# Order of the last chunk in an embedding and MLP kernel: layers behind products, stores ahead of reads

### What is the reference?

```python
e = jnp.stack([tbl_0[ids[:, 0]], ..., tbl_26[ids[:, 26]]], axis=1)   # 2048 x 27 x 128
xactions = jnp.einsum('bfd,bgd->bfg', e, e)
z = xactions[:, _TRIL_I, _TRIL_J]                                    # 2048 x 351
h = jnp.concatenate([z, dense_ctx], axis=1)                          # 2048 x 367
h = jnp.maximum(h @ W_top1 + b_top1, 0.0)                            # 512
h = jnp.maximum(h @ W_top2 + b_top2, 0.0)                            # 256
y = h @ W_top3                                                       # 1
```

### What does the change do?

There are three parts. In the last chunk all layers of chunk 6 stand behind all products of chunk 7, and the last chunk's layers of its two tiles are interleaved. The stores of both last tiles are issued ahead of the reads of either, on the three queues that do them. At the start, VectorE builds the first table's one-hot sets ahead of narrowing the wide ids, and from then on each table's sets one table earlier; ScalarE stores the narrow ids later.

```diff
-STEPS_LAST = STEPS + [("last1", 0), ("last2", 0), ("last3", 0), ("last1", 1), ("last2", 1), ("last3", 1)]
+STEPS_LAST = SELECTS + [("turn1", 0)] + PRODUCTS[0:2] + [("turn1", 1)] + PRODUCTS[2:3] + [
+              ("turn1", 2)] + PRODUCTS[3:4] + [("turn1", 3), ("turn1", 4)] + PRODUCTS[4:] + [
+              ("layer1", 0), ("layer1", 1), ("layer2", 0), ("layer2", 1), ("layer3", 0),
+              ("last1", 0), ("last2", 0), ("last1", 1), ("last3", 0), ("last2", 1), ("last3", 1)]
...
             for j in range(TILES):
-                cols = slice(j * TILE, (j + 1) * TILE)
                 for c in range(KC):
                     if c != REST:
...
+            for j in range(TILES):
                 sp.wait_ge(z_by_act, BANKS // 2 * last + BANKS_TILE // 2 * (j + 1))
                 sp.wait_ge(z_by_dve, BANKS // 2 * last + BANKS_TILE // 2 * (j + 1))
                 store_last(sp, j, 0, z_last_stored[j])
                 store_last(sp, j, 1, z_last_stored[j])
+            for j in range(TILES):
                 sp.wait_ge(z_last_stored[j], 16 * (2 + j))
                 sp.wait_ge(z_last_by_pool[j], 16 * (2 - j))
                 load_last_spans(sp, j, 0, last_ready[j][0])
...
                 store_last(pool, j, 3, z_last_by_pool[j])
+            for j in range(TILES):
                 pool.wait_ge(z_last_stored[j], 16 * (2 + j))
                 pool.wait_ge(z_last_by_pool[j], 16 * (2 - j))
...
                             copy_z(act, copy, k, i, z_by_act)
+                        if not more and i == BANKS - 1:
+                            store_last_part()
...
                     if kind == "last1":
                         if i == 0:
-                            store_last_part()
                             load_last_part()
...
-                if i == 0:
+                if i == RAW_AHEAD - 1:
                     act.wait_ge(ids_narrowed, 1)
                     act.dma_start(ids16.rearrange("i (k s) -> (i k) s", s=CHUNK), ids_narrow[:]
                                   ).then_inc(ids16_stored, 16)
...
-            dve.wait_ge(ids_wide_loaded, 16)
-            dve.tensor_copy(ids_narrow[:], ids_wide[:]).then_inc(ids_narrowed, 1)
             dve.wait_ge(row_ids_made, N_SELECTED)
             dve.tensor_copy(ps_r[0:RP, 0:sum(BLOCKS)], row_id[:]).then_inc(row_ids_placed, 1)
             dve.wait_ge(row_ids_placed, 1)
+
+            for at in range(sets_through(0)):
+                make_one_hot(0, at)
             for i in range(N_SELECTED):
+                if i == 1:
+                    dve.wait_ge(ids_wide_loaded, 16)
+                    dve.tensor_copy(ids_narrow[:], ids_wide[:]).then_inc(ids_narrowed, 1)
                 for at in range(NS):
-                    if SETS[at][0] == i:
+                    if SETS[at][0] == i + 1:
                         make_one_hot(0, at)
```

More of the change, by code:

```diff
@@ L378, in _ @@
             for j in range(TILES):
-                cols = slice(j * TILE, (j + 1) * TILE)
                 for c in range(KC):
                     if c != REST:
-                        load_dense(sp, packed_last, cols, slice(last * CHUNK + j * TILE, last * CHUNK + (j + 1) * TILE),
-                                   c, last_ready[j][c])
+                        load_dense(sp, packed_last, slice(j * TILE, (j + 1) * TILE),
+                                   slice(last * CHUNK + j * TILE, last * CHUNK + (j + 1) * TILE), c, last_ready[j][c])
+            for j in range(TILES):
                 sp.wait_ge(z_by_act, BANKS // 2 * last + BANKS_TILE // 2 * (j + 1))
```

### Where does the old version spend its time?

One profiled execution on the slowest core, in us unless ns is written; L12 is line 12 of the kernel. 1 busy time (PEld: TensorE's weight loads), 2 busy tenths in 40 slices (PEclk: granted clock), 3 DMA queues, 4 the chain that ended last, 5 costly groups with the idle time before them and its releaser, 6 DMA issues.

```text
span 376.2 us, 10551 instructions
## 1 busy us (share of the span) xinstructions
PE 348.5 (93%) x4162; PEld 327.6 (87%) x4162; DVE 243.8 (65%) x253; ACT 133.9 (36%) x333; POOL 264.5 (70%) x296
## 2 busy tenths in 40 slices
PE   2968799999999999999999999999999999999676
PEld 2857689998999899998999899998999899998565
DVE  4999968963599328963599428963599428930212
ACT  7878433334141433324241333324141333314100
POOL 6777777777777777777777777777777777774130
PEclk9989999999999999999999999999999999999969
DMA  7999225433334324523333314433345324321330
GB/s 205 272 255 234 74 58 161 100 86 84 96 105 108 84 57 126 104 78 85 86 110 104 91 51 132 109 71 81 84 115 107 86 55 130 84 61 37 50 67 3
DMA packets 37834, 38.43 MB, mean 102 GB/s; under 512 B 20680, under 2 KB 30995, under 8 KB 37816
## 3 DMA queue, kind: packets, MB, share of 16 engines
q0 software_dynamic: 9056, 18.26, 18.2%
q1 hardware_dynamic: 18381, 14.92, 15.1%
q10 hardware_dynamic: 10379, 5.00, 6.8%
HBM read 32.56 MB, written 5.59 MB: 101 GB/s over the span
## 4 chain that ended last, share of the span: by engine, by line
POOL 53%; issue 19%; PE 18%; DMA 5%; ACT 2%; POOLq 1%; DVE 1%; ACTq 0%; SPq 0%
POOL gathered L419 53%; PE ps_s L459 3%; PE ps_s L457 3%; PE ps_m L500 3%; DMA gathered<-tbl_dram,ids_all 2%; PE ps_t L469 2%; PE ps_m L508 2%; PE ps_g L487 2%; DMA gathered<-tbl_dram,ids_now 1%; PE ps_t L538 1%; PE ps_s L555 1%; DMA z_last<-z 1%; DMA packed_last<-z_last 1%; ACT table_hi L621 1%; ACT ps_g L621 1%
## 5 line engine op out<-in xcount | busy, mean ns | idle before, releaser
L419 POOL DMA_INDIRECT gathered<-tbl_dram,ids_now x238 | 225.2, 946 | 72.6 <-issue 72.3
L769 DVE TENSOR_TENSOR one_hot<-ids_rep,ps_r 125x1280 fp32r<-125x1280 int16 (+1 forms) x160 | 200.7, 1320 | 6.0 <-PE ps_s L459 5.6
L457 PE MATMUL ps_s<-one_hot,table_hi 125*128 125x256 f32 x704 | 178.2, 291 | 6.2 <-DVE table_lo L844 4.6
L459 PE MATMUL ps_s<-one_hot,table_lo 125*128 125x256 f32 x704 | 173.6, 285 | 0.0
L457 PEld LDWEIGHTS ps_s<-one_hot,table_hi 125*128 125x128 f32 x704 | 135.2, 192 | 7.5 <-issue 7.1
L459 PEld LDWEIGHTS ps_s<-one_hot,table_lo 125*128 125x128 f32 x704 | 135.1, 192 | 0.0
L621 ACT ACTIVATE feats<-ps_s 128x256 f32<-128x256 f32 x80 | 30.7, 384 | 125.3 <-PE ps_s L459 123.3
L487 PEld LDWEIGHTS ps_g<-feats 128*52 128x52 f32 x2048 | 53.4, 128 | 8.2 <-issue 7.5
L487 PE MATMUL ps_g<-feats 128*52 128x52 f32 x2048 | 57.3, 213 | 0.9 <-ACT feats L621 0.9
L616 DVE COPY z<-ps_g 116x416 f32<-116x416 f32 x32 | 18.9, 591 | 56.4 <-PE ps_g L487 55.7
L621 ACT ACTIVATE feats<-ps_t 128x512 f32<-128x512 f32 (+1 forms) x80 | 42.6, 533 | 35.5 <-PE ps_t L469 33.2
(11 more groups left out here) (52 smaller groups left out, 103.5 us busy)
## 6 DMA issues: line engine op xcount, KB each, us to landing
z_dram<-z SPq DMA_DIRECT2D x28, 169.0 KB
ids_rep<-ids ACTq DMA_DIRECT2D x14, 320.0 KB
gathered<-tbl_dram,ids_now POOLq DMA_INDIRECT x238
table_raw<-tbl_dram SPq DMA_DIRECT2D x6, 448.0 KB
table_raw<-tbl_dram SPq DMA_DIRECT2D x4, 560.0 KB
packed<-z_dram SPq DMA_DIRECT2D x56, 29.2 KB
packed<-z_dram SPq DMA_DIRECT2D x28, 22.8 KB
gathered<-tbl_dram,ids_all POOLq DMA_INDIRECT x34
```

Source lines behind the costliest of these rows:

```text
L419: pool.indirect_dma_start(gathered[:, j, s, :], None, tables[GATHERED[s]], bass.IndirectOffsetOnAxis(ids[:, s:s + 1], 0),).then_inc(rows_g ...
L457: pe.matmul(ps_s[:, i % 2, 0:CHUNK], table_hi[:, rows, :], picks, start=(first + b == 0), stop=False)
L459: mm = pe.matmul(ps_s[:, i % 2, 0:CHUNK], table_lo[:, rows, :], picks, start=False, stop=(first + b == BLOCKS[i] - 1))
L769: dve.tensor_tensor(one_hot[:, at % SET_RING, 0:n * CHUNK].rearrange("p (b s) -> p b s", b=n), ids_rep[0:RP, i, :].unsqueeze(1).broadcast_ ...
```

### How fast was the old version?

| what | value |
|---|---|
| median of 3 runs | 377.79 us (377.63 to 377.97) |
| the profiled execution's own time | 377.97 us |
| its span in the profile | 376.2 us |
| PE, PEld, DVE, ACT, POOL busy | 93%, 87%, 65%, 36%, 70% of the span |
| chain that ended last, by engine | POOL 53%, issue 19%, PE 18%, DMA 5% |
| POOL, L419, gathers, x238 | 225.2 us busy, 946 ns each, idle before 72.6 us, 72.3 of it issue |
| ACT, L677, ReLU of 128x256, x28 | 472 ns each |
| DVE, L779, ReLU of 128x256, x14 | 479 ns each |
| two banks of products in the chain (338.39) | 1.74 us |
| tile 1's first layer, first piece in the chain | starts 368.15 |
| last piece of the chain (DVE, y_sb) | starts 374.12, 0.16 us |

### Did it help?

Run time went up by 0.7%.

The changed kernel takes 380.17 us (median of 5 runs, 379.89 to 382.08) against 377.84 us before (5 runs, 377.63 to 378.04): ratio 1.007, 95% interval 1.0049 to 1.0091. It is 2.3 us slower. The profiled execution took 379.95 us, with a span of 378.1 us.

The account below looks back on a forecast made before the run. The prediction took GpSimd's gathers, one each 1.25 us, to bound the kernel near its end. 363.7 + 11.6 - 374.28 gave +1.0 us, with 0.5 us allowed for the clock: 379.3 us, range 377.2 to 381.8.

Parts of the forecast that it names:

- The wait for the gathers: Last chunk, tile 1: last rows land at 343.0 + 1.25 + 2.56 = 346.8, so the products end at about 350.7.
- The clock: Banks 4 to 7 of the last products: the gather wait can lower the granted clock, allowed 0.5 us on average.
- the sum: Kernel's end: last chunk's first layer starts at 363.7, plus 11.6, minus 374.28, net +1.0 us.
- The moved layers: Chunk 6's layers behind the last products: matmuls and three gaps of about 1.1 take 13.0 us.
- The end: From the last chunk's first layer to the end: 11.6 us, where it took 15.06 before.
- The earlier start: Kernel's start: gives almost nothing, as the gathers' pace stays; at most some 0.4 us.
- the likeliest case: Whole kernel: net +1.0 us and 0.5 us allowed for the clock; 379.3 us predicted, slower at chance 0.73.
- The case for a faster kernel: Earlier stages not held by gathers, landings a microsecond sooner, shorter ReLU gaps, clock up: about 376.2 us; faster, chance 0.17.

### Why was the prediction right in its direction and short in size?

**The main cause.** The last rows of the last tile land by the pace of GpSimd's gathers, one each 1.25 us. In every order of TensorE's work that kept all gathers the last one started between 342.0 and 343.0 us. Before, TensorE spent that stretch on the layers of chunk 6. The new order leaves it waiting, then runs the layers behind the products, with nothing between them. It gained something by it: the products end at 351.0 instead of about 354.1. But 13.4 us of layers now follow them, where before 5.1 us of waiting for the last chunk's entries did, so the last chunk's first layer starts 5.2 us later. From there to the last step it is 3.2 us less (11.65 instead of 14.90), most of it that layer at full clock, which leaves 1.9 us of loss. The new order alone took 379.92 us against 377.86 (ratio 1.0067), as much as the whole change (1.007). With only layer 1's 24 matmuls put back into the wait the kernel took 376.5 us against 378.36 (ratio 0.995). With the last nine gathers left out, the new order took 376.77 us and the old one 379.27, one execution each.

**The account.** From tile 1's turn 0 to the end, TensorE's idle time is, in the kernel before, 5.1 us for the last chunk's entries and three small waits, as its list of waits shows:

```profile
PE ps_t L562 <- DVE h L795: 0.7, 1, 0.7
PE ps_g L562 <- DVE h L795: 0.7, 1, 0.7
PE ps_s L555 <- DVE h L789: 0.5, 1, 0.5
```

| us | before | after |
|---|---|---|
| waits for gathered rows and their copies | 0 | 0.61 + 2.54 + 0.78 + 0.37 = 4.3 |
| gaps between the layers of chunk 6 | 0 | 0.99 + 0.93 + 1.04 = 3.0 |
| wait for the last chunk's entries | 5.1 | 0 |
| waits between the last chunk's layers | 0.5 + 0.7 + 0.7 = 1.9 | 0.54 + 0.70 = 1.2 |
| lost at the half clock | 5.04 - 2.80 = 2.2 | 1.5 + 0.6 = 2.1 |
| sum | 9.2 | 10.6 |

The 1.5 is 4.92 - 3.39, the four banks (the last tile's products) here and in a kernel with 24 unused matmuls put into the waits, where the clock stayed up. The 0.6 is that of the last two turns (1.13 + 0.46 here, 0.67 + 0.32 in a kernel with 12 unused matmuls in the longest wait). The change removed 8.0 us of losses (5.1, 0.7 and 2.2) and brought 9.4 (4.3, 3.0 and 2.1). The last step moved by 1.9 us (374.12 to 376.02), and TensorE reached turn 0 0.6 us earlier, so the stretch grew by 2.5 us, and 1.4 of them are assigned. The other 1.1 us I have not assigned in full. Part of it is that a group's last matmul runs out before each gap: each half of layer 1 took 2.87 us, where before the next group started 2.69 us after it, and layer 2 took 3.72 instead of 2 x 1.73, together 0.6 us.

**The wait for the gathers: right in kind, wrong in its number.** The prediction had the last rows land at 346.8, by adding the gather's period of 1.25 us and a DMA piece of 2.56 us. But that piece of the chain starts with the gather itself: in the changed kernel the gather and the DMA piece both start at 340.80, and the rows are there at 343.3.

```profile
340.80 0.95 POOL L424 DMA_INDIRECT gathered<-tbl_dram,ids_now  x1 [0.30 <-issue]
```

The trace of the kernel before shows the same: its piece of 2.56 us starts at 320.46, and so does the gather.

```profile
320.46 0.95 POOL L419 DMA_INDIRECT gathered<-tbl_dram,ids_now  x1 [0.30 <-issue]
```

So the last gather's rows land about 2.5 us after its start, an estimate of 344.6 after and 345.5 before. This step failed by 1.3 us for before and 2.2 for after. It also hid that the kernel before had overfilled its wait, and so was not held by the gathers there: its last turn ran at 348.57, some 3 us behind the landing, and its last four banks at 350.75.

```profile
348.57 0.27 PE L469 MATMUL ps_t<-ident,gathered 128*128 128x128 f32 x1
...
350.75 3.38 PE L487 MATMUL ps_g<-feats 128*52 128x52 f32 x128
```

The new order could finish the products earlier, and did, at 351.0 instead of about 354.1. The Trainium skill, DMA: Bandwidth & Descriptors, section "Anatomy of one DMA — SWDGE (gpsimd) path", puts the fixed part of a DMA that GpSimd issues at about 2.0 us, most of it completion and not data. The 2.52 us here, data included, is somewhat longer, and the trace does not part it.

**The clock: right in kind, under-sized.** The prediction allowed 0.5 us on average for a fall of the clock behind the wait. It fell to 0.50 while TensorE stood idle for 2.54 us, and turns and banks took 2.1 us longer. That the products ended at 351.0 against 350.7 foretold is luck: the landing was put 2.2 us too late, and against it stand these 2.1 us and some 0.4 for the last turn itself and its wait for the copy of the turn ahead, which the sum left out. The Trainium skill, TensorE: Matmul & The Clock Gate, section "What's actually happening", says that the throttled state is the default and activity releases it; the windows agree, with 0.50 behind the wait and 1.00 again only from 350 on, after about 4 us of products. With the longest wait filled by 12 unused matmuls the kernel took 378.4 to 378.9 us in four executions, at a mean granted clock of 0.995 to 0.999, and 379.8 to 380.6 us in six, at 0.990 to 0.994. The profiled one was of the six, so the clock's share of the measured time is supported and not settled.

**The moved layers: right, by two small misses.** Layers and gaps were put at 13.0 us; from 351.00 to 364.37 they took 13.4. The gaps were shorter (0.99, 0.93 and 1.04 against 1.1 each), and the matmuls longer (2.87 against 2.60 for each half of layer 1, 3.72 against 3.46 for layer 2).

**The end: right.** From the last chunk's first layer on 11.6 us were foretold; from 364.37 to the end of the last step at 376.18 it is 11.8.

**The earlier start brings nothing: right.** The new order with the old start took as long (379.92 us), and in both the gathers set when the last turns can run.

**The size.** Forecast were +1.5 us for the likeliest case (+1.0, and 0.5 for the clock), measured +2.3. The chain itself moved by 1.9. Against the sum without its clock term the products ended 0.3 us later, the layers took 0.4 more and the end 0.2 more: together the 0.9 us between +1.0 and +1.9. The clock term alone was 1.6 us too small, and the landing, 2.2 us too late in the sum, hid it. The case for a faster kernel, that landings come a microsecond sooner, the gaps are shorter and the clock stays up, held for the landings (2.2 us sooner) and by about 0.1 us each for the gaps, and the clock took it back.

**Still open.** The stores ahead of the reads were not tried alone. In the changed kernel they cost nothing that shows: without them and the new start it took 379.92 us, with them 380.17, and the last chunk's first layer waits for no entries in either; with layer 1 put back it waits 1.52 us for them, behind the second tile's stores, so there they may cost.

### What carries over to other kernels?

Before you move work behind a wait, ask what it was doing where it stood. Work that fills the time in which another engine's steady queue is still running is nearly free, and the clock stayed up with it here; moved behind the last arrival it costs its full length and every gap between its dependent steps. Match the filling to the wait: 24 unused matmuls delayed the last turns by 3.0 us, more than the 2.4 us by which the stretch behind got shorter. Real work in the wait (layer 1) was worth 3.7 to 4.6 us, though it delayed the products by 1 us, where 12 unused matmuls were worth 0.3 to 1.9.

### What did the runs show that was not expected?

- A gather of 128 rows shows 0.94 us busy and a step of 1.25 us on GpSimd, and its rows land 2.52 us after its own start (2.96 in the kernel with 12 unused matmuls in the wait), so landing overlaps the next gathers.
- The clock falls in some executions of a kernel and not in others. With 24 unused matmuls in the waits TensorE worked without a longer pause than 0.78 us and the last four banks took 3.39 us; with 12, waits of 0.36, 0.78 and 0.37 us around the last two turns were followed by a clock of 0.50 and 4.89 us in the profiled execution.
- Less work took longer in one case: the old order with nine gathers left out took 379.27 us in its one execution, 1.4 us more than with them. The 24 matmuls behind the pause took 5.97 us instead of 5.02, as the clock came back later, and the pause itself was 5.60 us instead of 5.08.
